# Edge arrays ahead of the node rows, and a last part whose pairs hold 128 slots, in a graph layer with a mixture of experts

**Trace summary.** One profiled execution on the slowest core, in us unless ns is written; L12 is line 12 of the kernel. 1 busy time (PEld: TensorE's weight loads), 2 busy tenths in 40 slices (PEclk: granted clock), 3 DMA queues, 4 the chain that ended last, 5 costly groups with the idle time before them and its releaser, 6 DMA issues. The chain is left out here.

```text
span 985.4 us, 22374 instructions
## 1 busy us (share of the span) xinstructions
PE 849.7 (86%) x5062; PEld 707.1 (72%) x5064; DVE 574.4 (58%) x1863; ACT 665.3 (68%) x1857; POOL 539.3 (55%) x574
## 2 busy tenths in 40 slices
PE   2856877998799989998898999772999999999893
PEld 1744755875588767886677777671999999999782
DVE  5979987998488876885444333675223332222184
ACT  0726779999987899886999886440555555555551
POOL 1437767777677677766777770222355555555200
PEclk9976999999899999999999999655999999999997
DMA  8533333333233233322334671643233334335292
GB/s 272 186 107 99 100 97 103 100 100 108 87 102 94 87 107 104 98 89 90 106 105 149 215 257 46 224 181 125 73 104 108 107 104 111 104 107 104 90 300 81
DMA packets 72735, 121.50 MB, mean 123 GB/s; under 512 B 12917, under 2 KB 50947, under 8 KB 72611
## 3 DMA queue, kind: packets, MB, share of 16 engines
q0 software_dynamic: 26160, 71.47, 23.6%
q1 hardware_dynamic: 43499, 45.39, 15.0%
q10 hardware_dynamic: 2952, 3.20, 1.0%
HBM read 98.60 MB, written 21.42 MB: 122 GB/s over the span
## 5 line engine op out<-in xcount | busy, mean ns | idle before, releaser
L343 POOL DMA_INDIRECT w_all<-h_table,w_all x392 | 384.6, 981 | 154.6 <-issue 108.1
L879 PE MATMUL bank<-w_all,spread 128*128 x1268 | 321.6, 394 | 31.7 <-ACT spread L415 17.5
L879 PEld LDWEIGHTS bank<-w_all,spread 128*128 128x128 f32 x1268 | 234.8, 194 | 91.6 <-issue 62.8
L415 ACT ACTIVATE spread<-spread,w_all 128x128 f32<-128x128 f32 x634 | 274.3, 479 | 0.5 <-ACT spread L412 0.3
L412 ACT ACTIVATE spread<-node_numbers,w_all 128x128 f32 x634 | 216.4, 388 | 48.0 <-PE bank L879 31.1
L604 DVE TENSOR_TENSOR nodes<-nodes,bank 128x256 f32 x317 | 132.4, 418 | 102.2 <-PE bank L879 77.3
L1103 ACT ACTIVATE tile_work<-bank,b_columns 128x128 f32<-128x128 f32 x256 | 73.3, 368 | 112.2 <-PE bank L1216 101.8
L1203 PEld LDWEIGHTS bank<-tile_work,w_now 128*128 128x128 f32 x1024 | 126.0, 194 | 3.4 <-issue 0.2
L1203 PE MATMUL bank<-tile_work,w_now 128*128 128x128 f32 x1024 | 126.5, 277 | 0.1
L1216 PE MATMUL bank<-w_all,tile_work 128*128 x512 | 120.8, 379 | 0.0
L1050 POOL DMA_INDIRECT expert_out<-tile_work,put_row x64 | 62.5, 976 | 106.4 <-DVE tile_work L1396 103.2
(11 more groups left out here) (209 smaller groups left out, 918.7 us busy)
## 6 DMA issues: line engine op xcount, KB each, us to landing
w_all<-in_L_ffn_w_dram SPq DMA_DIRECT2D x32, 512.0 KB, 8.9
b_now<-in_L_ffn_b_dram SPq DMA_DIRECT2D x64, 128.0 KB, 2.9
h_table<-w_all SPq DMA_DIRECT2D x25, 256.0 KB, 2.1
w_all<-h_table,w_all POOLq DMA_INDIRECT x392
w_all<-expert_out SPq DMA_DIRECT2D x24, 256.0 KB, 4.4
z_rows<-normed_nodes POOLq DMA_DIRECT2D x25, 128.0 KB, 5.0
out_dram<-w_all SPq DMA_DIRECT2D x24, 128.0 KB, 3.2
nodes<-in_x_dram SPq DMA_DIRECT2D x4, 640.0 KB, 15.9
```

Of the source, the lines that this page charges most:

```text
L343: G.indirect_dma_start(m.fetched[:, g_all % RING, h, :], None, m.h_table, bass.IndirectOffsetOnAxis(ap=index[:, k % 2, g, h:h + 1], axis=0 ...
L415: A.activation(to(h), to(h), ACT.Relu, scale=field(2, h), bias=field(1, h)).then_inc(s["spread_made"], 1)
L879: last = T.matmul(pair_tile[J % 3], spread[:, J % RSP, h, :], m.fetched[:, bass.ds(at, 1), h, :].rearrange("p a d -> p (a d)"), start=(h = ...
```

**Old kernel.**

- time, median of 3: 992.21 us (991.45 to 993.42)
- profiled execution, its own time: 987.27 us
- its span: 985.4 us
- busy: TensorE, ScalarE: 849.7 us, 665.3 us
- busy: VectorE, GpSimd: 574.4 us, 539.3 us
- first gather starts: 66.9 us
- first and last pass of the pairs (L879) start: 83.9 us, 619.2 us
- last gather starts: 589.6 us

**Computes.**

```python
xn = layernorm(x)                                  # 3125 nodes x 256, float32
# graph part: 50,000 edges, dst sorted, src random
h = xn @ weight_l
msgs = edge_weight[:, None] * h[dst]               # edge_col = dst
gnn = segment_sum(msgs, src) + bias_l + xn @ weight_r + bias_r
# linear attention, 4 heads of 64
q, k, v = heads(xn @ wq.T), ln(heads(xn @ wk.T)), ln(heads(xn @ wv.T))
mix = merge(q @ (k.T @ v / 3125)) @ wo.T + bo
x = x + gnn + mix
x = x + ffn(layernorm(x))                          # 16 experts, top 2, then a norm
```

**Change tried.** At the front, the node rows and `weight_l` are issued once the three edge arrays have landed, and the other weights follow the node rows on SP's queue. The first two placed batches come after tiles 14 and 19 rather than 19 and 24. The sums of v are a 129th column of the matmul that sums k and v, rather than a matmul of one column. The three bias rows are added in bfloat16 as three terms each, in one matmul of 67 rows (zero rows between). In the last part a pair is one half (128 slots) and a bucket: 122 steps of one matmul rather than 73 steps of two. A k and v tile inside it takes nine steps, and a mix comes every three steps. ScalarE makes the halves of two such steps together.

```diff
+LAST_HALF = [2 - (EP * n <= (2 * g - 1) * P) for n, g in zip(PARTS, GROUPS)]
+FINE = (0, 0, 0, 0, 1)
+UNITS = [2 * (g - 1) + half if fine else g for g, half, fine in zip(GROUPS, LAST_HALF, FINE)]
-PAIRS = [g + NT - 1 for g in GROUPS]
+PAIRS = [u + NT - 1 for u in UNITS]
...
-MIX_FIRST, MIX_EVERY = FOLD + 12, 2
+MIX_FIRST, MIX_EVERY, MIX_LATE = FOLD + 10 * LAST_SLOW, 3, 4
...
             sp.wait_ge(s["cleared"], 1)
+            sp.wait_ge(s["edges"], 48)
             for g in range(TI):
...
+            for to, of in ((wk_sb, m.wk), (wv_sb, m.wv), (wo_sb, m.wo), (wq_sb, m.wq), (wr_sb, m.wr)):
+                sp.dma_start(to[:, :, :], chunked(of)).then_inc(s["w_loaded"], 16)
...
+            act.wait_ge(s["edges"], 48)
+            act.dma_start(wl[:, :, :], chunked(m.wl)).then_inc(s["wl_loaded"], 16)
...
-                if t in (19, 24):
-                    place(0, (t - 19) // 5, 0, HB)
+                if t + 1 in (15, 20):
+                    place(0, (15, 20).index(t + 1), 0, HB)
...
                 for x in range(DC):
-                    v = kv[0:rows_in, D + x * P:D + (x + 1) * P]
-                    T.matmul(b_acc[:, x * P:(x + 1) * P], v, kv[0:rows_in, x * P:(x + 1) * P], start=False, stop=False)
-                    T.matmul(b_vs[:, x:x + 1], v, ones[0:rows_in, 0:1], start=False, stop=False)
+                    T.matmul(b_sums[:, x, :], kv[0:rows_in, DC + x, 0:P], kv[0:rows_in, x, :], start=False, stop=False)
...
-                T.matmul(b_mix[i % 2][:, 0:D], ones[0:3, :], bias_rows[0:3, :], start=True, stop=False)
+                T.matmul(b_mix[i % 2][:, 0:D], ones_low[0:67, :], bias_parts[0:67, :], start=True, stop=False)
...
+                if FINE[k]:
+                    last = T.matmul(pair_tile[J % 3], spread[:, (HALVES[J] - 1) % (2 * RSP), :],
+                                    m.fetched.rearrange("p a h d -> p (a h) d")[:, bass.ds(at, 1), :].rearrange("p a d -> p (a d)"),
+                                    start=True, stop=True)
+                else:
+                    for h in range(2):
+                        last = T.matmul(pair_tile[J % 3], spread[:, (HALVES[J] - 2 + h) % (2 * RSP), :],
+                                        m.fetched[:, bass.ds(at, 1), h, :].rearrange("p a d -> p (a d)"), start=(h == 0), stop=(h == 1))
```

More of the change, by code:

```diff
@@ L42 @@
 B0 = [c // HB for c in COL0]
-LAST_HALF = [2 - (EP * n <= (2 * g - 1) * P) for n, g in zip(PARTS, GROUPS)]
 GT, JT = sum(GROUPS), sum(PAIRS)
+PART_OF = [k for k in range(PN) for _ in range(PAIRS[k])]
+STEP_OF = [J for J in range(JT) for _ in range(1 if FINE[PART_OF[J]] else 2)]
+HALVES = list(itertools.accumulate(1 if FINE[k] else 2 for k in PART_OF))
 NGM, NPM, CWM = max(GROUPS), max(PAIRS), max(CODES)
@@ L188, with kv_steps @@
 TABLE_STEPS = [table_share * n // 100 for n, table_share in zip(PAIRS, (40, 58, 58, 58, 58))]
-KV_FIRST, KV_EVERY = J0[2] - 8, 6
-FOLD = KV_FIRST + KV_EVERY * NT + 2
-MIX_FIRST, MIX_EVERY = FOLD + 12, 2
-W1_FIRST = FOLD - J0[PN - 1] + 14
-assert MIX_FIRST + MIX_EVERY * (NT - 1) + 3 < JT
+SLOW = [2 if FINE[k] else 1 for k in PART_OF]
+def kv_steps():
+    at, J = [], J0[2] - 8
+    for _ in range(NT):
+        at.append(J)
+        J += 9 if FINE[PART_OF[J]] else 6
+    return at, J
+KV_AT, FOLD = kv_steps()
+KEYS, SQUARE, REDUCE, ROOT, SCALE, GATHER = ({at + (fine if FINE[PART_OF[at]] else coarse): i for i, at in enumerate(KV_AT)}
+                                             for coarse, fine in ((0, 0), (1, 2), (2, 3), (3, 5), (4, 6), (5, 8)))
+LAST_SLOW = SLOW[-1]
+PROJECT, MIXED, WEFF, WEFF_ADD = FOLD + 2 * LAST_SLOW, FOLD + 4 * LAST_SLOW, FOLD + 6 * LAST_SLOW, FOLD + 9 * LAST_SLOW
+MIX_FIRST, MIX_EVERY, MIX_LATE = FOLD + 10 * LAST_SLOW, 3, 4
+MIX, MIX_ADD = {}, {}
+for i in range(NT):
+    MIX[MIX_FIRST + MIX_EVERY * i], MIX_ADD[MIX_FIRST + MIX_EVERY * i + MIX_LATE] = i, i
+W1_FIRST = (WEFF_ADD + 3 - J0[PN - 1]) // LAST_SLOW + 3
+assert max(MIX_ADD) < JT and FOLD >= J0[PN - 1] and W1_FIRST < GROUPS[PN - 1] - 10
 def halves(k, g):
@@ L218, in due_pieces @@
     return first + min(rest, -(-(j + 1 - last) * rest // (PAIRS[k] - 4 - last)))
-def tile_at(J, first, every):
-    i, r = divmod(J - first, every)
-    return i if r == 0 and 0 <= i < NT else None
 def edge_stage(nc, m):
@@ L243, in edge_stage @@
         code = a.cut([4 * EC], BF16)
-        squares, kv = a.cut([2 * D]), a.cut([2 * D])
+        squares, kv = a.cut([2 * D]), a.cut([2 * DC, P + 1])
         kvT, t1, t2, mixed = fold.cut([DC, P]), fold.cut([DC, P]), fold.cut([DC, P]), fold.cut([DC, D])
@@ L252, in edge_stage @@
         hot_g, iota_w = ph.sb("onehot_group", [HB // 2 * NGM * 2], BF16), ph.sb("node_numbers", [NT * P], FP16)
-        spread, bits = ph.sb("spread", [RSP, 2, P]), ph.sb("slot_bits", [2, CWM], I32)
+        spread, bits = ph.sb("spread", [2 * RSP, P]), ph.sb("slot_bits", [2, CWM], I32)
         rest = Arena(m.W2, NE * FC * D, m.edge_words)
@@ L256, in edge_stage @@
         index = index.rearrange("p (w g h) -> p w g h", w=2, h=2)
-        fields = fields.rearrange("p (w x h g) -> p w x h g", w=2, x=3, h=2)
+        unit_fields = fields.rearrange("p (w x u) -> p w x u", w=2, x=3)
+        fields = fields.rearrange("p (w x g h) -> p w x h g", w=2, x=3, h=2)
         part_bits, zero_h = rest.cut([2, 2, NGM], I32), rest.cut([512], BF16)
@@ L265, in edge_stage @@
         slot, slot_i, slot_j, slot_f = ph.sb("slot", [NMAX]), ph.sb("slot_i", [NMAX], I32), ph.sb("slot_j", [NMAX], I32), ph.sb("slot_f", [NMAX])
-        bias_rows = ph.sb("bias_rows", [D])
+        bias_rows, bias_parts, ones_low = ph.sb("bias_rows", [D]), ph.sb("bias_parts", [D], BF16), ph.sb("ones_low", [P], BF16)
         ssum, root, rs, vsum = ph.sb("kv_sum", [8]), ph.sb("kv_root", [8]), ph.sb("kv_scale", [8]), ph.sb("v_sum", [DC])
@@ L273, in edge_stage @@
                  "arrived free paired added spread_made prepared prep_read kv_psum squared reduced kv_rooted kv_ready "
-                 "kv_used kv_folded mixed_psum mixed_ready weff_psum weff_ready mix_psum mix_added w1_in")
+                 "kv_used kv_folded mixed_psum mixed_ready weff_psum weff_ready mix_psum mix_added w1_in bias_zero bias_split")
         s = {n: ph.sem(n) for n in names.split()}
         x_in, h_stored, landed = ph.sems("x_in", TI), ph.sems("h_stored", TB), ph.sems("landed", RING)
-        w_total = 16 * 15
+        w_total = 16 * 21
         pair_tile = [m.bank[b][:, 0:D] for b in (0, 1, 7)]
@@ L281, in edge_stage @@
         b_kv, b_acc, b_misc = m.bank[4], m.bank[5], m.bank[6]
-        b_ks, b_vs = m.bank[5][:, D:D + P], m.bank[5][:, D + P:D + P + DC]
+        b_sums, b_ks = b_acc[:, 0:DC * (P + 1)].rearrange("p (x q) -> p x q", x=DC), m.bank[5][:, DC * (P + 1):DC * (P + 1) + P]
         b_mixed, b_weff, b_mix = m.bank[2], m.bank[3], (m.bank[4], m.bank[6])
@@ L296, in _ @@
             sp.dma_start(m.Y[0:TAIL, NT - 1, :], m.x[N - TAIL:N, :]).then_inc(x_in[TI - 1], 16)
+            for to, of in ((wk_sb, m.wk), (wv_sb, m.wv), (wo_sb, m.wo), (wq_sb, m.wq), (wr_sb, m.wr)):
+                sp.dma_start(to[:, :, :], chunked(of)).then_inc(s["w_loaded"], 16)
+            for to, of in ((kg_sb, m.kg), (kb_sb, m.kb)):
+                sp.dma_start(to[:, :], of.unsqueeze(0).to_broadcast([P, HEAD])).then_inc(s["w_loaded"], 16)
+            for to, of in ((vg_sb, m.vg), (vb_sb, m.vb)):
+                for half in range(2):
+                    sp.dma_start(to[half * HEAD:(half + 1) * HEAD, :], of.unsqueeze(1)).then_inc(s["w_loaded"], 16)
+            sp.dma_start(iota_w[:, :].bitcast(F32), m.consts[:, K_END + H_END // 2:K_END + H_END // 2 + NT * P // 2]).then_inc(s["numbers"], 16)
+            sp.wait_ge(s["bias_zero"], 1)
+            for at in (0, 32, 64):
+                for t, of in enumerate((m.bl, m.br, m.bo)):
+                    sp.dma_start(bias_rows[at + t:at + t + 1, :], of.unsqueeze(0)).then_inc(s["w_loaded"], 16)
             both = m.h_table.rearrange("(s r) d -> r s d", s=2)
@@ L311, in _ @@
                             sp.wait_ge(s["tabled"], kb + 1)
-                        done = sp.value_load(rows[0:1, kb, 2, G - BACK - G0[kb]:G - BACK - G0[kb] + 1], min_val=1, max_val=JT)
+                        unit = min(2 * (G - BACK - G0[kb]) + 1, UNITS[kb] - 1) if FINE[kb] else G - BACK - G0[kb]
+                        done = sp.value_load(rows[0:1, kb, 2, unit:unit + 1], min_val=1, max_val=JT)
                         sp.wait_ge(s["paired"], done)
@@ L394, in _, with read_numbers @@
             bucket_of, place_of = numbers_of[0:8], numbers_of[8:16]
-            def spread_weights(J):
-                k = max(q for q in range(PN) if J0[q] <= J)
-                j = J - J0[k]
+            def read_numbers(k, j):
                 if j == 0:
@@ L403, in spread_weights @@
                     act.load(numbers_of, rows[0:1, k, 0:2, j:j + 8])
-                g = act.snap(place_of[j % 8], min_val=G0[k] + 1, max_val=G0[k] + GROUPS[k])
```

(126 more changed lines are left out.)

**Outcome.** Change in run time: -1.2%.

The changed kernel takes 978.93 us (median of 4, 978.41 to 980.8), against 991.83 us (989.35 to 993.42) for the kernel before beside it. The ratio is 0.988, 95% interval 0.985 to 0.990: 1.2% faster, where 3.3% was forecast, and 3 us above the range.

A forecast was written before the change was run, and what follows sets the result against it. It took VectorE's chain to bound the front, TensorE and ScalarE the middle, TensorE the last part: 992 - 7 - 10 - 16 = 959 us, range 943 to 976.

The forecast's parts named there:

- the gain of the last part: Last part, where TensorE is full: 121 us before, 105 us after, 16 us less.
- The half pairs: Last part: 122 steps of two passes each rather than 73 of four, ahead of the mixes at ScalarE's 0.77 us a half.
- the stretch with mixes: Last part: 72 steps with mixes of four passes and a cheap bfloat16 bias, about 252 passes, 61 us.
- the tail behind it: Last part, the 21 steps after those with mixes: 16 us.
- The bfloat16 bias: Last part: a cheap bias, making mixes four passes rather than six, inside the 61 us for 72 steps.
- The stretch ahead of the mixes: Start of the last part: 20 steps of about 35 us become 29 at ScalarE's pace, 28 us with folding waits.
- The front: VectorE's chain before the gathers: 6 us back from dst, some from earlier places, VectorE's own work stays; 7 us less.
- The joined v sums: Middle: 25 kv tiles drop 100 one-column passes, about 16 us of TensorE; ScalarE follows for part, 10 us less.
- The way in which it could end slower: Half steps cost an engine round trip, 1.1 us: last part 134 us, middle and front gains lost, about 1005 us; slower 0.05.
- The gathers: Last 98 gathers at 1.26 us each take 123 us but run up to 16 groups (40 us) ahead, so they allow it.

**Why the prediction was wrong.**

The direction was right, the size was not: 33 us were forecast, 12.9 came. The step that failed is the gain of the last part: it was to fall from 121 to 105 us, 16 us less, and the traces have 115.3 and 112.2 us, 3.1 us less. The main cause is its pairs of 128 slots. They save TensorE 48 passes, 11.5 us at the prediction's price of 0.24 us a pass, and cost time instead. With the last part in pairs of 256 slots again, with the folding and mixes at their old steps, and all else of the change kept, the kernel takes 968.3 us, against 978.9 as changed and 991.8 before. So the other edits bring 24 us, and the half pairs take 10.7 of them back.

- **The half pairs, forecast to save.** The prediction took TensorE's two passes and ScalarE's 0.77 us as the price of a half step, and never priced VectorE, which now adds 122 times in the last part rather than 73. Each add takes 0.42 us and, where it has to wait for the add before, starts 0.20 us behind its end. With only half the columns added the kernel took 973.3 us, 5.7 us less, so the length of the adds bears on about half of the loss. The rest was not isolated. In that kernel a half step still takes TensorE 0.64 us at the least, where two passes inside a pair of 256 slots take 0.43 us. The forecasts of the stretch with mixes, 61 us, and of the tail behind it, 16 us, held (62.3 and 16.3 us measured). What they hid is that pairs of 256 slots would have done better: 72.1 us for the two together, with the bfloat16 bias. The 0.24 us a pass was read among mixes with the float32 bias and had the idle time around that bias in it; without it, a pass of the 256-slot pairs takes 0.21 us.
- **The bfloat16 bias, counted as a small help.** The prediction had it inside the sum, as mixes of four passes rather than six. It is the largest gain of the change: with the float32 bias back, the kernel with 256-slot pairs takes 984.6 us, 16.3 us more, and the changed kernel 9.9 us more. A mix and two steps take 3.42 us with the float32 bias and 2.70 us with the bfloat16 one. Of those 0.72 us the passes are 0.32 (two of 0.21 us against one bfloat16 matmul of 0.11 us); the other 0.40 us is idle time around the weight load of three rows.
- **The stretch ahead of the mixes, put too long before and too short after.** This is where most of the last part's 16 us went missing: 35 us were put for the first 20 steps before and 28.6 came, 28 us for the 29 half steps after and 34.0 came. The prediction let ScalarE set the pace of the half steps, but ScalarE was busy for only 23.7 of those 34.0 us. VectorE splits the bias rows into their bfloat16 terms and folds k and v there, from 506.35 to 514.4 us with two adds between, and TensorE, whose banks the adds free, waits three times, 6.4 us in all; before, it waits for an add once, 2.8 us. The split was priced at nothing; it takes VectorE 2.7 us (506.35 to 509.0). Behind the longest wait TensorE's granted clock is 0.50 until about 521.7 us, where it stayed at 1.00 before. TensorE works for 5.8 us at that level, which costs it 3 us by an estimate from the 1.91 us that four passes took there against 1.03 us. With 256-slot pairs this stretch also takes longer than before, 31.9 us, with waits of 1.7 and 3.0 us and the lower clock from 517 to 520 us only. How much the split costs by itself was not measured.
- **The front, 7 us forecast, 3.6 measured.** Undoing it alone gives 982.5 us. The chain on VectorE was the right one, but it gave back less: dst is there 2.4 us sooner, and VectorE's waits ahead of the first gather fell by 2.9 us for dst and 2.7 us for the places. Against that its waits for ScalarE grew from 0.9 to 2.3 us and its own work by 1.0 us, which leaves 3.2 us. The prediction expected 6 us from dst alone, but the edge arrays by themselves still take 7.0 us of VectorE's waiting.
- **The joined v sums, 10 us forecast, 5.0 measured.** Undone alone they give 983.9 us. The prediction priced each of four passes a tile by its weight load's busy time, 16 us in all. They save TensorE only 0.34 us a tile, 8.5 us, as loads and matmuls overlap. The Trainium skill, "TensorE: Matmul & The Clock Gate", section "LDWEIGHTS (loading the stationary operand)", says that a load's time goes by its columns and not its rows. The trace agrees: 182 ns for the three-row load of the bias and 190 ns for 128 rows.
- **The way in which it could end slower** was that a half step costs a round trip between the engines, 1.1 us. It named the right place with the wrong size: about 0.73 us a half step behind the last mix and 0.87 us with a mix every three steps (62.3 us for 72 steps). That was enough to lose 10.7 us against pairs of 256 slots, not to turn the result.

The gathers were no limit, as forecast: the last starts at 589.1 us in the changed kernel and the last pass at 610.9 us.

**What to carry to other kernels.**

Splitting a unit of work into smaller ones to skip empty halves multiplies everything that each unit does once: its add, its waits, its gap on TensorE. Price a unit by the slowest engine's start-to-start time, for every engine that it touches, and read a pass's price from a stretch without the work that the change removes. When several edits go in together, undo the one that the argument rests on: here the kernel with its old pairs back was 10.7 us faster, and a side edit, the bias, carried the gain.

**What the runs showed that was not expected.**

- A float32 matmul of three rows costs far more than its two passes: 0.63 us from its first start to the next matmul's start, and 0.33 us in which no weights are loaded ahead of its own load and again ahead of the load behind it. The bfloat16 matmul of 67 rows costs 0.11 us to the next start. Whether the type or the number of rows makes the gap was not separated.
- An add on VectorE that waits for the add before starts 0.62 us after it. Work that doesn't wait for it starts sooner: the first instruction of the bias split starts 0.33 us after an add of 0.41 us (506.02 and 506.35 us), and independent statistics about 0.32 us apart (four in 1.39 us). The Trainium skill, "VectorE: DVE Perf Modes", section "The DRAIN you can't avoid", measured that a semaphore after each of eight VectorE copies cost nothing extra; in these traces an add that waits for the add before starts 0.20 us beyond its end. How much of that is the wait, and how much is finding the add's address, was not separated.
- Halving an add's columns took it from 0.42 to 0.29 us. If its time goes in proportion to the columns beyond a fixed part, that part is 0.16 us, an estimate from these two sizes.
